# Full-width matmuls instead of pairs of half-width ones in three kinds of units of an attention kernel

## The chip, the cores and the metric

The kernel runs on one core of one Trainium2 chip. The metric is the device time in microseconds (us). TensorE (PE) multiplies, VectorE (DVE), ScalarE (ACT) and GpSimd (POOL) work on tiles, SyncE (SP) issues the DMAs.

## The reference

One transformer block on x of shape 4 x 1024 x 128, all in float32: a layer norm, 16-head attention with rotary positions and a residual, then a second layer norm, a feed-forward part with 4-bit quantised operands (352 wide) and a residual. The part that the change touches is the attention:

```python
x = x + attn(_layernorm(x))
# attn:
qkv = xn @ w_qkv                      # 128 -> 3 * 16 heads * 64
q, k, v = jnp.split(qkv, 3, axis=-1)
qr, kr = (rotate(q), rotate(k))
scores = jnp.einsum('bhid,bhjd->bhij', qr, kr) * 64 ** -0.5
probs = jax.nn.softmax(scores, axis=-1)
out = jnp.einsum('bhij,bhjd->bhid', probs, v)
return out.transpose(0, 2, 1, 3).reshape(b, n, INNER) @ w_out + b_out
```

## The kernel before

The 4 batches with 16 heads each are worked off as 32 pairs of heads (PAIRS = 32). The two heads of a pair have 64 dimensions each and together fill 128 partitions. The loop `over_pairs` runs `pair(P)` for P from -2 to 32, and each call has 8 slots (d = 0 to 7). What a slot issues on TensorE, in this order, is:

- `max_scores` (L1217): a block of the scores of the next pair, for the row maxima; 64 rows of the array by 128 columns, the two heads beside each other in the upper and lower rows.
- `scores` twice (L1156): three or four products each, of the same 64 by 128 shape.
- `max_scores` again.
- at most one or two "units" of the table UNITS: K0 to K3 (`project_kq`, keys and queries of the pair P + 2, L1197), V0 and V1 (`project_v`, values of P + 1, L1182), or O0 and O1 (`output_projection` of P - 1, L1245).
- `times_v` twice (L1169): probabilities times values, with 128 rows by 64 columns, one head in the left and one in the right half of the array.
- behind it, in some slots, B (`max_transpose`, L1225: 128 by 128), S (`softmax_sums`, L1234: 128 by 32), X or Y (transposes, 128 by 128).

In the kernel before, K, V and O units have the shape of `times_v`: each product is split in two halves of 64 columns (`for a in range(2)`), which go to partitions 0 to 63 and 64 to 127 of the same bank `ms`. A K unit is 2 matmuls of 512 moving columns, a V or O unit is 8 of 128. Each float32 matmul stands in the trace as two records of LDWEIGHTS and two of MATMUL; they are called passes below. A K unit is thus 4 records, a V or O unit 16.

All units share the one bank `ms`: `bank(...)` on L1135 makes TensorE wait until the unit before has been read out (semaphore `ms_free`). K units are read by DVE (L919, L920), V units by ACT (L665), O units by DVE (L949), B by ACT (L674), S by ACT (L682). The order on TensorE is fixed by this code; nothing is scheduled at run time. The pairs are followed by the feed-forward part (`over_groups`), where `gate_and_up` (L1304) and `down` (L1331) are full 128 by 128 matmuls; the last two O units stand among them.

Of the kernel before, what the change touches and what calls it, by code (L numbers as in the profile page):

```python
# [15 lines left out]
PART = 128  # L16
BATCH, TOKENS, D = 4, 1024, 128
HEADS, HD = 16, 64
# [10 lines left out]
CH = 512  # L29
RING = 8  # L30
STEPS = 2 * JT
HALF = TPB // 2
# [28 lines left out]
def block_program(nc, ctx, x_d, gamma_d, beta_d, wqkv_d, wout_d, bout_d, wg_d, wu_d, wd_d,  # L61
                  cos_d, sin_d, ident_d, sums_d, recips_d, out_d):
    def sb(name, shape, dt=F32):
        return ctx.enter_context(nc.sbuf_tensor(name, shape, dt))

    def sem(name):
        return ctx.enter_context(nc.semaphore(name))
# [12 lines left out]
    wqkv = sb("wqkv", [PART, 2, 3, PART])  # L80
    wout = sb("wout", [PART, D])
# [24 lines left out]
    oT = sb("oT", [PART, 2, TOKENS])  # L106
# [37 lines left out]
    ms = ctx.enter_context(nc.psum_tensor("ms", [PART, CH], F32))  # L144
# [14 lines left out]
    mx_full, mx_free, ms_full, ms_free = (sem(n) for n in ("mx_full", "mx_free", "ms_full", "ms_free"))  # L159
# [75 lines left out]
    def unit_bank(L, u):  # L235

        return (ms, po, mx[:, 0], mx[:, 1])[u] if L == 0 else ms
# [9 lines left out]
    def read_out(engine, unit):  # L247

        engine.wait_ge(ms_free, order_of[unit] + 1)
# [859 lines left out]
    def _(pe):  # L1109
        mm = nc.tensor.matmul  # L1110
# [3 lines left out]
        for c in range(2):  # L1114
            pe.wait_ge(xn_done, HALF * c + HALF)
            for t in range(HALF):
                last = nc.tensor.transpose(halves[c][:, bass.ts(t, PART)], xn[:, HALF * c + t, :], ident[:, :])
# [15 lines left out]
        def bank(unit):  # L1133

            wait(pe, ms_free, order_of[unit])  # L1135
# [37 lines left out]
        def batch(X):  # L1173
            return xnT[:, (X // PPB) * TOKENS:(X // PPB + 1) * TOKENS]

        def project_v(N, u):
            bank(("V", N, u))
            pe.wait_ge(pair_in[N % 2], 16 * (N // 2 + 1))
            for t in range(HALF):
                for a in range(2):  # L1180
                    first = PART * (HALF * u + t) + HD * a
                    last = mm(ms[HD * a:HD * a + HD, bass.ts(t, PART)], batch(N)[:, first:first + HD],  # L1182
                              wqkv[:, N % 2, 2, :], start=True, stop=True)
            last.then_inc(ms_full, 1)

        def project_kq(L, u):
            s, c = u // 2, u % 2
            if L > 0:
                bank(("K", L, u))
            if u == 0:  # L1190
                pe.wait_ge(xnT_done, 2)
                if L // PPB > 0:
                    read_out(pe, ("X", L // PPB, 1))
            pe.wait_ge(pair_in[L % 2], 16 * (L // 2 + 1))
            for a in range(2):
                cols = slice(HD * a, HD * a + HD)
                last = mm(unit_bank(L, u)[cols, :], wqkv[:, L % 2, 1 - s, cols], batch(L)[:, bass.ts(c, CH)],  # L1197
                          start=True, stop=True)
            last.then_inc(ms_full, 1)

        def max_scores(N, u):
            banks, t, half = max_unit(N, u)
# [35 lines left out]
        def output_projection(F, u):  # L1238
            bank(("O", F, u))
            pe.wait_ge(norm_done, 2 * F + u + 1)  # L1240
            pe.wait_ge(wout_in, 16 * (F + 1))
            for t in range(HALF):
                for a in range(2):
                    first = PART * (HALF * u + t) + HD * a
                    last = mm(ms[HD * a:HD * a + HD, bass.ts(t, D)], oT[:, F % 2, first:first + HD], wout[:, :],  # L1245
                              start=True, stop=True)
            last.then_inc(ms_full, 1)

        def pair(P):
            for d in range(JT):  # L1250
# [9 lines left out]
                for kind, X, u in units_at(P, d):  # L1260
                    if kind == "K":
                        project_kq(X, u)
                    if kind == "V":
                        project_v(X, u)
                    if kind == "O" and present(P):
                        output_projection(X, u)
# [72 lines left out]
        def group(g, q):  # L1339

            gate_and_up(g, (2, 3))
            if g < 2:
                output_projection(PAIRS - 1, g)
            if g == 1:
                read_out(pe, ("O", PAIRS - 1, 1))
            if g < GROUPS - 1:
                gate_and_up(g + 1, (0, 1))
            if g > 1:
                down(g - 2)
# [46 lines left out]
```

## Time and profile before

| | |
|---|---|
| median of three runs | 1539.5 us (1539.24 to 1541.53) |
| the profiled execution | 1539.5 us, its span 1537.7 us |
| PE busy | 1458.0 us (95%) |
| POOL busy | 1346.2 us (88%) |
| DVE busy | 1159.8 us (75%) |
| ACT busy | 896.4 us (58%) |
| share of PE in the chain that ended last | 87% |

The span runs from the first to the last instruction of the profiled execution; what is left of its time, 1.8 us, lies around it. Busy time of PE counts the time in which at least one matmul record is open. The ends of matmul records are modelled, so the way to read what a pass costs is the distance from its start to the start of the next.

### The profile page before, as it was taken

How to read it: one execution, taken by the hardware profiler on the slowest of the kernel's cores; microseconds unless marked ns; L12 is line 12 of the kernel's file. 1: busy time of each engine (PE TensorE's matmuls, PEld its weight loads, DVE VectorE, ACT ScalarE, POOL GpSimd, SP SyncE). 2: the span in 40 equal slices, each digit the busy share in tenths (PEclk: the TensorE clock that was granted, in tenths of full speed). 3: DMA queues.
4: the chain of work that ended last, by engine and by line, in shares of the span. 5: the costliest groups of instructions: out<-in, count | busy, mean ns of one | idle time of the engine just before them, and what ended most of it. 6: DMA issues, size and time to landing. Idle time of an engine off the chain costs nothing.

```text
span 1537.7 us, 28203 instructions
## 1 busy us (share of the span) xinstructions
PE 1458.0 (95%) x10537; PEld 771.2 (50%) x10537; DVE 1159.8 (75%) x1566; ACT 896.4 (58%) x1384; POOL 1346.2 (88%) x789
## 2 busy tenths in 40 slices
PE   4799999999999999999999999999999999997677
PEld 2345555555555455555555455555555455553455
DVE  7887777777777777777778777777777778754786
ACT  1366666666666666766566666666666656663222
POOL 3599999889889899999889899999889899975774
PEclk9899999999999999999999999999999999999898
DMA  5211121112111121111211111122112111100001
GB/s 142 48 37 49 36 50 50 41 50 49 49 45 33 45 50 35 50 41 49 49 49 45 36 43 49 36 50 48 42 50 50 45 45 33 31 25 16 7 14 35
DMA packets 69207, 67.26 MB, mean 44 GB/s; under 512 B 26512, under 2 KB 52432, under 8 KB 69072
## 3 DMA queue, kind: packets, MB, share of 16 engines
q1 hardware_dynamic: 69072, 65.46, 17.0%
q8 instruction: 85, 1.39, 0.4%
q14 instruction: 50, 0.41, 0.1%
HBM read 29.25 MB, written 2.62 MB: 21 GB/s over the span
## 4 chain that ended last, share of the span: by engine, by line
PE 87%; DVE 8%; issue 2%; ACT 2%; POOL 1%; DMA 0%; SPq 0%; ACTq 0%; DVEq 0%; POOLq 0%
PE po L1169 28%; PE st L1156 24%; PE mx L1217 11%; PE ms L1197 8%; PE ms L1234 4%; PE ms L1182 4%; PE ms L1245 4%; PE ms L1225 1%; PE mx L1304 1%; PE st L1304 1%; DVE probs L848 1%; DVE negmax L893 1%; DVE st L842 1%; POOL psum_keys L398 1%; DVE probs L1061 1%
## 5 line engine op out<-in xcount | busy, mean ns | idle before, releaser
L398 POOL TENSOR_TENSOR psum_keys<-psum_keys,probs 128x1024 f32<-128x1024 f32 x256 | 610.0, 2383 | 72.8 <-ACT probs L659 50.6
L659 ACT ACTIVATE probs<-st 128x1024 f32<-128x1024 f32 x512 | 497.5, 1028 | 122.3 <-PE st L1156 117.9
L893 DVE TENSOR_REDUCE negmax<-mx 128x2 f32<-128x1024 f32 x322 | 393.4, 1222 | 121.3 <-PE mx L1217 121.0
L1169 PE MATMUL po<-probs,v 128*64 128x512 f32 x2048 | 483.5, 593 | 0.0
L895 DVE TENSOR_REDUCE negmax<-mx 128x1 f32<-128x512 f32 x186 | 128.6, 692 | 183.4 <-PE mx L1217 183.4
L1169 PEld LDWEIGHTS po<-probs,v 128*64 128x64 f32 x2048 | 141.7, 137 | 218.9 <-issue 164.3
L1217 PE MATMUL mx<-keys_hi,queries_hi 64*128 64x512 f32 x1016 | 231.6, 452 | 13.8 <-DVE negmax L893 6.9
L1156 PE MATMUL st<-queries_lo,keys_hi 64*128 64x512 f32 x1024 | 201.9, 391 | 0.0
L1156 PE MATMUL st<-queries_hi,keys_hi 64*128 64x512 f32 x1024 | 201.7, 390 | 0.0
L1156 PE MATMUL st<-queries_hi,keys_lo 64*128 64x512 f32 x1024 | 201.7, 391 | 0.0
L1217 PEld LDWEIGHTS mx<-keys_hi,queries_hi 64*128 64x128 f32 x1016 | 95.8, 185 | 167.1 <-issue 124.8
L531 POOL TENSOR_TENSOR kq<-kq 128x1024 f32<-128x1024 f32 x62 | 147.8, 2383 | 18.0 <-DMA kq<-sin_part 17.0
L909 DVE TENSOR_REDUCE first_sum<-probs 128x512 f32<-128x1024 f32 x128 | 158.9, 1242 | 6.0 <-ACT probs L659 6.0
L674 ACT ACTIVATE max_rows<-ms,mask 128x128 fp32r<-128x128 f32 x256 | 79.3, 369 | 139.9 <-PE ms L1225 139.9
L398 POOL TENSOR_TENSOR psum_keys<-probs 128x1024 f32<-128x1024 f32 x64 | 152.6, 2384 | 7.3 <-ACT probs L659 7.2
L1197 PE MATMUL ms<-xnT,wqkv 128*64 128x512 f32 x500 | 137.6, 629 | 2.8 <-DVE sin_part L920 1.9
L897 DVE TENSOR_REDUCE negmax<-max_copy 128x1 f32<-128x512 f32 x186 | 127.7, 687 | 9.6 <-ACT max_copy L687 9.4
L687 ACT ACTIVATE max_copy<-mx 128x512 f32<-128x512 f32 x186 | 111.0, 597 | 12.6 <-PE mx L1217 0.4
L1156 PEld LDWEIGHTS st<-queries_hi,keys_hi 64*128 64x128 f32 x1024 | 96.1, 184 | 22.5
L1156 PEld LDWEIGHTS st<-queries_lo,keys_hi 64*128 64x128 f32 x1024 | 96.1, 184 | 22.1
L1156 PEld LDWEIGHTS st<-queries_hi,keys_lo 64*128 64x128 f32 x1024 | 96.6, 185 | 14.6 <-issue 2.0
L682 ACT ACTIVATE sums_kept<-ms 128x256 f32<-128x256 f32 x64 | 24.6, 384 | 122.8 <-PE ms L1234 122.8
(173 smaller groups left out, 1770.2 us busy)
## 6 DMA issues: line engine op xcount, KB each, us to landing
kq<-sin_part SPq DMA_DIRECT2D x256, 128.0 KB, 2.4
rsum<-recips SPq DMA_DIRECT2D x128, 128.0 KB, 2.9
wqkv<-in_L_attn_w_qkv_dram SPq DMA_DIRECT2D x32, 192.0 KB, 2.8
resid<-in_L_attn_x_dram SPq DMA_DIRECT2D x4, 512.0 KB, 8.1
wout<-in_L_attn_w_out_dram SPq DMA_DIRECT2D x32, 64.0 KB, 2.6
out_dram<-resid SPq DMA_DIRECT2D x8, 256.0 KB, 2.3
sums<-sums_kept SPq DMA_DIRECT2D x64, 4.0 KB
spread<-sums SPq DMA_DIRECT2D x64, 4.0 KB, 1.5
```

What stands on the lines that cost most here:

```text
L398: nc.gpsimd.tensor_tensor(psum_keys[:, c], first, probs[:, (STEPS * P + i) % RING], ALU.add)\
L531: add = nc.gpsimd.tensor_tensor(raw[s], raw[s], swp[s], ALU.add)
L659: nc.scalar.activation(probs[:, step_n % RING], st[step_n % 2][:, :], ACT.Exp, scale=SCALE)\
L687: nc.scalar.activation(max_copy[:, :], mx[:, 1], ACT.Copy).then_inc(max_copied, 1)
L893: nc.vector.tensor_reduce(out, banks[:, :], AX.X, ALU.max, negate=True).then_inc(mx_free, 1)
L895: nc.vector.tensor_reduce(out[:, 0:1], banks[:, 0], AX.X, ALU.max, negate=True).then_inc(mx_free, 1)
L897: nc.vector.tensor_reduce(out[:, 1:2], max_copy[:, :], AX.X, ALU.max, negate=True).then_inc(copy_reduced, 1)
L909: nc.vector.tensor_reduce(first_sum[:, c, a], probs[:, 0:FIRST_KEYS, a].rearrange("p r n -> p n r"), AX.X, ALU.add).then_inc(key_part, 1)
L1156: last = mm(st[step_n % 2][:, a], stationary[rows], moving[rows], start=(n == 0 and tile < 2), stop=(n == len(terms) - 1), skip_group_chec ...
L1169: last = mm(po[HD * a:HD * a + HD, :], v[:, P % 2, KEY_ORDER[jt], HD * a:HD * a + HD], probs[:, step_n % RING, a], start=(jt == 0), stop=( ...
L1197: last = mm(unit_bank(L, u)[cols, :], wqkv[:, L % 2, 1 - s, cols], batch(L)[:, bass.ts(c, CH)], start=True, stop=True)
L1217: last = mm(banks[:, a, :], queries_hi[rows, N % SETS, bass.ts(t, PART)], keys_hi[rows, N % SETS, keys], start=(half == 0), stop=True, ski ...
```

## The change

In `project_v`, `project_kq` and `output_projection` the loop over the two halves is taken out. One matmul of 128 stationary columns does what two of 64 did. A K unit becomes 1 matmul, a V or O unit 4. Operands, banks, results and semaphores stay.

```diff
@@ project_v
             for t in range(HALF):
-                for a in range(2):
-                    first = PART * (HALF * u + t) + HD * a
-                    last = mm(ms[HD * a:HD * a + HD, bass.ts(t, PART)], batch(N)[:, first:first + HD],
-                              wqkv[:, N % 2, 2, :], start=True, stop=True)
+                last = mm(ms[:, bass.ts(t, PART)], batch(N)[:, bass.ts(HALF * u + t, PART)], wqkv[:, N % 2, 2, :],
+                          start=True, stop=True)
             last.then_inc(ms_full, 1)
@@ project_kq
-            for a in range(2):
-                cols = slice(HD * a, HD * a + HD)
-                last = mm(unit_bank(L, u)[cols, :], wqkv[:, L % 2, 1 - s, cols], batch(L)[:, bass.ts(c, CH)],
-                          start=True, stop=True)
-            last.then_inc(ms_full, 1)
+            mm(unit_bank(L, u)[:, :], wqkv[:, L % 2, 1 - s, :], batch(L)[:, bass.ts(c, CH)], start=True, stop=True)\
+                .then_inc(ms_full, 1)
@@ output_projection
             for t in range(HALF):
-                for a in range(2):
-                    first = PART * (HALF * u + t) + HD * a
-                    last = mm(ms[HD * a:HD * a + HD, bass.ts(t, D)], oT[:, F % 2, first:first + HD], wout[:, :],
-                              start=True, stop=True)
+                last = mm(ms[:, bass.ts(t, D)], oT[:, F % 2, bass.ts(HALF * u + t, PART)], wout[:, :],
+                          start=True, stop=True)
             last.then_inc(ms_full, 1)
```

The instructions keep their places. Below, a row names the line, the tile that is written and the operands; its last figures are the partitions of the output (the columns of the array that are in use) by the moving columns, and x2 says that the row stands for two matmuls. First TensorE around a K unit in the steady part, before:

```order
L1156 MATMUL st<-max_rows,one_rows 128x512 x2
L1217 MATMUL mx<-keys_hi,queries_hi 128x512 x2
L1197 MATMUL ms<-xnT,wqkv 64x512 x2
L1169 MATMUL po<-probs,v 64x512 x4
L1217 MATMUL mx<-keys_hi,queries_hi 128x512 x2
```

The same place in the changed kernel, whose line numbers are a little lower:

```order
L1156 MATMUL st<-max_rows,one_rows 128x512 x2
L1212 MATMUL mx<-keys_hi,queries_hi 128x512 x2
L1193 MATMUL ms<-xnT,wqkv 128x512
L1169 MATMUL po<-probs,v 64x512 x4
L1212 MATMUL mx<-keys_hi,queries_hi 128x512 x2
```

The K unit shared its shape with the `times_v` behind it, and now does not. The second place is a slot with an O unit and a B unit, before (a V unit reads alike):

```order
L1217 MATMUL mx<-keys_hi,queries_hi 128x512 x2
L1245 MATMUL ms<-wout,oT 64x128 x8
L1169 MATMUL po<-probs,v 64x512 x4
L1225 MATMUL ms<-ident,maxcol 128x128
L1217 MATMUL mx<-keys_hi,queries_hi 128x512 x2
```

And in the changed kernel:

```order
L1212 MATMUL mx<-keys_hi,queries_hi 128x512 x2
L1238 MATMUL ms<-wout,oT 128x128 x4
L1169 MATMUL po<-probs,v 64x512 x4
L1220 MATMUL ms<-ident,maxcol 128x128
L1212 MATMUL mx<-keys_hi,queries_hi 128x512 x2
```

Here too only the shape and the number of the unit's matmuls differ, while what stands before and behind it is the same.

## Rows read from the trace of the kernel before

**Rows 1.** The page: span, busy times, and the chain by engine.

```profile
span 1537.7 us, 28203 instructions
...
PE 1458.0 (95%) x10537; PEld 771.2 (50%) x10537; DVE 1159.8 (75%) x1566; ACT 896.4 (58%) x1384; POOL 1346.2 (88%) x789
...
PE 87%; DVE 8%; issue 2%; ACT 2%; POOL 1%; DMA 0%; SPq 0%; ACTq 0%; DVEq 0%; POOLq 0%
```

**Rows 2.** Steady stretch 60 to 1400 us: busy by engine, clock, DMA.

```profile
core 0: us, PE busy (x) PEld busy (x) DVE busy (x) ACT busy (x) POOL busy (x), PEclk, DMA share, GB/s
60.00:1400.00 1340.00, 1331.26 (x9920) 690.43 (x9921) 1012.33 (x1322) 847.70 (x1257) 1241.27 (x711) 1.00 0.17 43
```

**Rows 3.** Groups of PE matmuls: records, busy us, mean ns of one, idle.

```profile
L1197 PE MATMUL ms<-xnT,wqkv 128*64 128x512 f32 x500 | 137.6, 629 | 2.8 <-DVE sin_part L920 1.9 <-ACT xnT L606 0.9
L1182 PE MATMUL ms<-wqkv,xnT 128*64 128x128 f32 x1024 | 70.8, 281 | 3.7 <-DVE sin_part L920 3.0 <-ACT v L665 0.7
L1245 PE MATMUL ms<-wout,oT 128*64 128x128 f32 x1024 | 70.0, 279 | 0.0
```

**Rows 4.** Timeline of PE around a K unit: start us, length us, what.

```profile
604.15 1.08 PE L1197 MATMUL ms<-xnT,wqkv 128*64 128x512 f32 x4
605.06 1.89 PE L1169 MATMUL po<-probs,v 128*64 128x512 f32 x8
606.87 0.50 PE L1217 MATMUL mx<-keys_hi,queries_hi 64*128 64x512 f32 x2
```

**Rows 5.** Timeline of the weight loads in the same stretch.

```profile
604.15 0.20 PEld L1197 LDWEIGHTS ms<-xnT,wqkv 128*64 128x64 f32 x4 [0.24 <-issue]
604.63 0.14 PEld L1169 LDWEIGHTS po<-probs,v 128*64 128x64 f32 x2 [0.29 <-ACT probs L659]
...
605.92 0.14 PEld L1169 LDWEIGHTS po<-probs,v 128*64 128x64 f32 x2 [0.28 <-issue]
```

**Rows 6.** Timeline of PE, then of weight loads, around a V unit.

```profile
626.92 1.09 PE L1182 MATMUL ms<-wqkv,xnT 128*64 128x128 f32 x16
627.84 1.03 PE L1169 MATMUL po<-probs,v 128*64 128x512 f32 x4
...
628.27 0.14 PEld L1169 LDWEIGHTS po<-probs,v 128*64 128x64 f32 x2 [0.29 <-issue]
```

**Rows 7.** Full-width L1304, then L1169: timeline of PE, then of loads.

```profile
1399.76 0.76 PE L1304 MATMUL mx<-wuT,xnT 128*128 128x352 f32 x2
1400.45 1.51 PE L1169 MATMUL po<-probs,v 128*64 128x512 f32 x6
...
1400.93 0.14 PEld L1169 LDWEIGHTS po<-probs,v 128*64 128x64 f32 x2 [0.28 <-issue]
```

**Rows 8.** Timeline of PE, full-width L1304 matmuls behind each other.

```profile
1490.60 0.76 PE L1304 MATMUL mx<-wuT,xnT 128*128 128x352 f32 x2
1491.20 0.86 PE L1304 MATMUL st<-wgT,xnT 128*128 128x352 f32 x2
1491.90 0.76 PE L1304 MATMUL st<-wuT,xnT 128*128 128x352 f32 x2
```

**Rows 9.** Timeline of PE, full-width passes of 128 moving columns.

```profile
1493.64 0.94 PE L1331 MATMUL po<-wdT,probs 128*128 128x128 f32 x6 [0.33 <-ACT probs L760]
1494.41 0.49 PE L1311 MATMUL ms<-ident,probs 128*128 128x128 f32 x3
1494.74 0.83 PE L1331 MATMUL po<-wdT,probs 128*128 128x128 f32 x6
...
1495.41 0.27 PE L1311 MATMUL st<-ident,probs 128*128 128x128 f32 x1
```

**Rows 10.** Waits, 120 to 1400 us: us in total, times, longest.

```profile
PEld ms L1234 <- ACT v L665: 26.1, 29, 0.9
PEld ms L1225 <- DVE sin_part L920: 25.5, 28, 0.9
PEld ms L1225 <- DVE resid L949: 24.3, 30, 0.8
PEld ms L1234 <- DVE sin_part L920: 22.7, 28, 0.8
```

## The prediction

> **What bounds the kernel now.** I read the page first. PE is busy for 95% of the span and makes up 87% of the chain that ended last; the next engine in that chain, DVE, has 8% [rows 1]. Then the busy times of the steady stretch, 60 to 1400 us: PE is busy for 1331.26 of 1340 us at a granted clock of 1.00, the 2.4 GHz level, so only 8.7 us are open there; POOL is next with 1241 us [rows 2]. Since ends of matmul records are modelled, I went on to the timeline of TensorE, where starts are measured, and asked what each kind of pass costs from start to start. Nearly everything follows without a wait, so a cost added to TensorE in this stretch is added to the time, less what falls into waits.
>
> **What the halves cost now.** The two halves of a split product don't run after each other. Around a K unit [rows 4, 5] the four records of L1197 take from 604.15 to 605.06, 0.91 us: the first two together 0.48 (the second pass begins with the loads of 604.63), the next two 0.43. Four passes of 512 columns one after the other could not fit in that: 0.43 us is what one record takes (2 x 512 columns at 2.4 GHz is 0.427). The first two records take 0.05 longer, because after a change of shape their weights (64 columns) aren't loaded ahead. So the pair is already as fast as one full-width pass could be, and the change can't win array time.
>
> **What a full-width pass costs.** In L1304, 128 by 128, a matmul of two passes of 352 columns takes 0.60 (1490.60 to 1491.20) when its weights came ahead, and 0.70 (1491.20 to 1491.90) when it had to wait and load them first [rows 8]. 0.60 is 2 x 2 x 352 columns at 2.4 GHz (0.587) and a little; for 512 columns a pass is the same 0.43. The load that isn't hidden costs 0.10 to 0.107, against 0.05 for 64 columns. With 128 moving columns, six passes of L1331 take 0.67 (1494.74 to 1495.41) when nothing is exposed, 0.112 each, and 0.77 with the first load exposed [rows 9]. Eight come to 0.77 + 2 x 0.112 = 0.99, against 0.92 for a V unit now [rows 6].
>
> **What a change of shape costs.** Before the change a unit shares the shape of `times_v`, so L1169 follows a K unit without a gap and with its weights loaded. Afterwards there is a change of shape there.
> - 128 by 128 to 128 by 64 stands in the trace in rows 7: L1304 at 1399.76, L1169 at 1400.45. That is 0.69 for two passes that take 0.60 without a change [rows 8]: 0.09. It stands three times in the whole trace, each time with 0.09 more.
> - 128 by 64 to 64 by 128, for comparison: the last two passes of L1169 begin at 605.92 and L1217 at 606.87, 0.95 for 2 x 0.43: again 0.09 [rows 4, 5].
> - And the first pass of L1169 behind a change takes 0.48 (1400.45 to 1400.93) instead of 0.43 (627.84 to 628.27 behind a V unit): 0.05 for its exposed load [rows 6, 7].
>
> The change of shape ahead of the unit (from L1217, 64 by 128) is there before and after. From that shape straight to 128 by 128 no undisturbed row exists; I take the same gap as to 128 by 64. The bounds on all changes are 0 (no drain at all) and 0.11 (0.09 with the rounding of the two starts).
> The Trainium skill states the rule for this (TensorEngine Tiling (Array Packing), Key Properties): changing the tiling mode, not just the tile, drains TensorE. The 0.09 above agrees with it.
>
> **The sum.** A K unit: 0.055 for its own load + 0.095 + 0.05 = 0.20 us. A V or O unit: 0.07 for the unit + 0.095 + 0.05 = 0.215. There are 128, 64 and 64 of them (512, 1024 and 1024 records with the twelve of L1197 that go to other banks, at 4, 16 and 16 each [rows 3]). Behind 119 K, 62 V and 62 O units stands a `times_v`; the other K and V units are in the prologue, where only the load is added, some 0.5 us. The last two O units stand between gate matmuls of 128 by 128, where two changes of shape go away, some 0.25 us each; but TensorE waits for DVE there, so I count at most 0.5 off. Together 119 x 0.20 + 124 x 0.215 + 0.5 - 0.5 = 23.8 + 26.7 = 50.5 us.
>
> **What falls into waits.** A B unit must wait until the K2 unit has been read out by DVE, an S unit until V1 has been read by ACT. In the waits table these have 0.91 us of idle loads each (25.5 / 28) and 0.90 (26.1 / 29), while their sisters behind O0 and K1, whose bank is free in time, have 0.81 [rows 10]. So 57 times TensorE really waits for 0.1 us. Between unit and B or S, TensorE now spends 0.15 us more, while the reading ends 0.05 to 0.07 later. These 0.1 us vanish: -5.5. Of the 8.7 us in which PE isn't busy in the steady stretch, waits for DVE and ACT to free the banks of the maxima, I take half to be filled, since each slot gives DVE 0.2 us more: -4.5. Bounds here: none of either, or all 14.2.
> No other engine's work grows. POOL and DVE get more air, no DMA moves, and no instruction of theirs changes place. Reading the units begins 0.05 us later in a slot of 5 us; what covers it is the rest of that slot.
> 50.5 - 5.5 - 4.5 = 40.5, on 1539.5 for the profiled execution (span 1537.7 and 1.8 around it), which is the median of the runs too: 1580, or 1581 with the rounding of the terms.
>
> **Rivals.**
> 1. *The change of shape between two 128-row shapes costs nothing behind these units*, the drain of rows 7 being special to L1304. Then only the loads stay: 119 x 0.055 + 124 x 0.07 = 15 us, if L1169's first load is hidden too, less 5 to 10 for waits: 1547. Against it: three occurrences with 0.09 and no exception.
> 2. *Loads aren't hidden between full-width passes.* Then each pass behind the first pays 0.107: K + 0.107, V and O + 7 x 0.107. 119 x 0.107 + 124 x 0.75 = 106 us on top: 1686. Rows 9 speak against it, with passes of 0.112 of which a load of 0.107 would leave nothing for 0.107 of streaming.
> The Trainium skill has a rule that would make this so (TensorE: Matmul & The Clock Gate, Part 3, What overlaps and what doesn't): a weight load overlaps with matmuls in flight only when its row group differs. Rows 8 and 9 don't agree with it, as all rows are in use there and the loads still run under the passes.
> 3. *Faster: TensorE is held by the number of its instructions in V and O units*, 16 loads and 16 matmuls in 0.92 us now [rows 6], half of that after. If each of these 32 costs 0.029 us, halving gives 124 x 0.46 = 57 us back, against 124 x 0.145 + 119 x 0.20 = 42 for changes of shape: 1525. It decides if a V or O unit falls below 0.92 - 42 / 124 = 0.58 us, which is 0.07 for each of its 8 full-width passes. Rows 9 have 0.112, just what 2 x 128 columns take at 2.4 GHz (0.107), so nothing but the columns counts there.
> 4. *No change*: rival 1 with all waits filled, 15 - 14: 1540.
>
> **How the numbers follow.** My forecast has 80%, rival 1 9%, costlier passes (rival 2 or a part of it) 5%, rival 3 3%, no change 3%. Less than 0.2% (3 us) can't be told from no change. The forecast's own ends: nothing hidden, and changes at 0.11: 119 x 0.215 + 124 x 0.23 = 54, 1593; all waits filled, with changes at 0.08 (-3.6): 50.5 - 14.2 - 3.6 = 32.7, 1572. I reach down a bit for a drain that is partly hidden: 1568 to 1593. Faster 0.03, same 0.03, slower 0.94.
>
> **What would show it.** In the timeline after: a K unit of two records, with some 0.53 + 0.52 us to the start of L1169 (now 0.91), its first pass of L1169 at 0.48; a V or O unit of 8 records that ends some 1.08 us after its start (now 0.92). B and S units with the same idle of loads in both kinds. PE records fewer by 128 x 2 + 128 x 8 = 1280. If L1169 begins 0.96 behind the start of a K unit, rival 1 is right; if passes within a V unit stand over 0.2 apart, rival 2; if near 0.06, rival 3. The forecast is wrong in its last step if the gaps are as said but the time is above 1590 (waits don't fill) or below 1570.

## The result and the profile after

| | before | after |
|---|---|---|
| median | 1539.6 us (1539.2 to 1541.5, 4 runs) | 1578.9 us (1578.4 to 1579.8, 4 runs) |
| the profiled execution | 1539.5 us, span 1537.7 | 1578.3 us, span 1576.5 |
| PE busy | 1458.0 us | 1501.7 us |
| share of PE in the chain | 87% | 89% |

The changed kernel takes 1.0253 times as long (95% interval 1.0235 to 1.0271): 39.3 us more, with 1280 matmul records fewer. The page of the changed kernel, span, busy times, chain by engine, and the matmuls of `times_v` and of the K units:

```profile
span 1576.5 us, 25643 instructions
...
PE 1501.7 (95%) x9257; PEld 786.5 (50%) x9257; DVE 1162.1 (74%) x1566; ACT 896.3 (57%) x1384; POOL 1345.7 (85%) x789
...
PE 89%; DVE 7%; issue 2%; ACT 1%; DMA 0%; SPq 0%; ACTq 0%; DVEq 0%
...
L1169 PE MATMUL po<-probs,v 128*64 128x512 f32 x2048 | 495.9, 605 | 0.0
...
L1193 PE MATMUL ms<-xnT,wqkv 128*128 128x512 f32 x250 | 145.1, 663 | 1.3 <-ACT xnT L606 0.9
```

The instructions of DVE, ACT and POOL are as many as before and as busy; only TensorE changed [rows 1]. The matmuls of L1169 themselves were not touched, and yet their busy time went from 483.5 to 495.9 us: that is the exposed load of the first pass behind each unit. The line of the page before:

```profile
L1169 PE MATMUL po<-probs,v 128*64 128x512 f32 x2048 | 483.5, 593 | 0.0
```

The steady stretch of the changed kernel, 60 to 1440 us:

```profile
core 0: us, PE busy (x) PEld busy (x) DVE busy (x) ACT busy (x) POOL busy (x), PEclk, DMA share, GB/s
60.00:1440.00 1380.00, 1373.24 (x8693) 704.02 (x8691) 1014.87 (x1322) 848.00 (x1257) 1241.14 (x712) 1.00 0.17 42
```

The granted clock is 1.00 as before, the 2.4 GHz level, and DVE's, ACT's and POOL's work is the same to 3 us [rows 2]. TensorE isn't busy for 6.8 us here instead of 8.7. Of these, 5.3 us are the same six waits for ACT's reading of a maxima bank, before and after (us in total, times, longest):

```profile
PE mx L1217 <- ACT max_copy L687: 5.3, 6, 1.0
PE mx L1212 <- ACT max_copy L687: 5.3, 6, 1.0
```

The timeline of TensorE around a K unit and, apart from it, around a V unit, first its matmuls, then the loads (start us, length us, what):

```profile
620.87 1.12 PE L1193 MATMUL ms<-xnT,wqkv 128*128 128x512 f32 x2
621.93 1.51 PE L1169 MATMUL po<-probs,v 128*64 128x512 f32 x6
...
622.41 0.14 PEld L1169 LDWEIGHTS po<-probs,v 128*64 128x64 f32 x2 [0.28 <-issue]
...
599.15 1.16 PE L1180 MATMUL ms<-wqkv,xnT 128*128 128x128 f32 x8
600.24 1.51 PE L1169 MATMUL po<-probs,v 128*64 128x512 f32 x6
...
600.73 0.14 PEld L1169 LDWEIGHTS po<-probs,v 128*64 128x64 f32 x2 [0.28 <-issue]
```

A K unit takes 1.06 us to the start of L1169 (0.91 before [rows 4]), a V unit 1.09 (0.92 [rows 6]), and the first pass of L1169 behind either 0.48 or 0.49 (0.43 [rows 6]).

### The profile page after: what moved, and what is told of

Same layout as the page of the kernel before. It is cut to its first block, busy times and chain, and to the rows that moved or that the text cites. A ratio compares the mean times of both kernels' runs of the same rounds, so it can differ in the third digit from the quotient of the medians.

```text
span 1576.5 us, 25643 instructions
## 1 busy us (share of the span) xinstructions
PE 1501.7 (95%) x9257; PEld 786.5 (50%) x9257; DVE 1162.1 (74%) x1566; ACT 896.3 (57%) x1384; POOL 1345.7 (85%) x789
## 4 chain that ended last, share of the span: by engine, by line
PE 89%; DVE 7%; issue 2%; ACT 1%; DMA 0%; SPq 0%; ACTq 0%; DVEq 0%
PE po L1169 30%; PE st L1156 24%; PE mx L1212 11%; PE ms L1193 8%; PE ms L1180 4%; PE ms L1238 4%; PE ms L1229 4%; PE ms L1220 1%; PE mx L1297 1%; PE st L1297 1%; DVE probs L848 1%; DVE st L842 1%; DVE negmax L893 1%; DVE probs L1061 0%; ACT xnT L637 0%
## 5 line engine op out<-in xcount | busy, mean ns | idle before, releaser
L1169 PE MATMUL po<-probs,v 128*64 128x512 f32 x2048 | 495.9, 605 | 0.0
L893 DVE TENSOR_REDUCE negmax<-mx 128x2 f32<-128x1024 f32 x322 | 393.3, 1222 | 129.4 <-PE mx L1212 129.2
L1169 PEld LDWEIGHTS po<-probs,v 128*64 128x64 f32 x2048 | 124.2, 136 | 256.2 <-issue 171.5
L1193 PE MATMUL ms<-xnT,wqkv 128*128 128x512 f32 x250 | 145.1, 663 | 1.3 <-ACT xnT L606 0.9
```

Source lines behind the costliest of these rows:

```text
L893: nc.vector.tensor_reduce(out, banks[:, :], AX.X, ALU.max, negate=True).then_inc(mx_free, 1)
L1169: last = mm(po[HD * a:HD * a + HD, :], v[:, P % 2, KEY_ORDER[jt], HD * a:HD * a + HD], probs[:, step_n % RING, a], start=(jt == 0), stop=( ...
L1193: mm(unit_bank(L, u)[:, :], wqkv[:, L % 2, 1 - s, :], batch(L)[:, bass.ts(c, CH)], start=True, stop=True)\
```

## The experiments

The expectations call "shape theory" what the prediction says: a change of shape costs TensorE about 0.095 us, and the next weight load stands in the open. Differences and ratios are taken against runs of the kernel before from the same occasion: their median was 1539.8 us for the first four experiments and 1540.7 us for the last four. The traces are compared with the one trace of the kernel before.

**Only the K units full-width.** The new `project_kq`, the old `project_v` and `output_projection`:

```diff
-            for a in range(2):
-                cols = slice(HD * a, HD * a + HD)
-                last = mm(unit_bank(L, u)[cols, :], wqkv[:, L % 2, 1 - s, cols], batch(L)[:, bass.ts(c, CH)],
-                          start=True, stop=True)
-            last.then_inc(ms_full, 1)
+            mm(unit_bank(L, u)[:, :], wqkv[:, L % 2, 1 - s, :], batch(L)[:, bass.ts(c, CH)], start=True, stop=True)\
+                .then_inc(ms_full, 1)
```

> Only the K units (project_kq) are full-width, V and O units stay in halves. Shape theory: the start of a K unit to the start of the L1169 behind it goes from 0.91 to 1.06 us and the first L1169 pass from 0.43 to 0.48, so 119 x 0.20 = 23.7 us more on TensorE; 28 waits of 0.1 us ahead of B units behind K2 vanish (-2.8), and about half of the other waits that the full change filled (-2.7): 1558, range 1554 to 1562. Rival, cost by full-width passes (the whole change has 256 in K units and 1024 in V and O units, so K has 1 part in 5 of 39 us): 1547. Rival, gain by fewer instructions: K units would lose 512 of 2560 records, and the time would be below 1540.

Measured: 1554.9 us, 1.0094 times the time before (1.0079 to 1.0109), 15.1 us more. The size lies with the shape theory (1558) and 3 us below its value. Those 3 us are waits that were filled; this kernel's waits of weight loads, 120 to 1400 us (us in total, times, longest):

```profile
PEld ms L1222 <- DVE sin_part L920: 22.7, 28, 0.8
...
PEld mx L1214 <- DVE negmax L893: 2.8, 4, 0.8
```

The B units behind K2 don't wait any longer (25.5 before [rows 10]), as expected. The second row is the surprise: loads of `max_scores` held by DVE's reading of a maxima bank, 4 times here (7 times in the whole change, in the same window). In the kernel before it is 31 times:

```profile
PEld mx L1217 <- DVE negmax L893: 12.2, 31, 0.8
```

**Only the V and O units full-width.** The old `project_kq`, the other two as in the change, as

```diff
-                for a in range(2):
-                    first = PART * (HALF * u + t) + HD * a
-                    last = mm(ms[HD * a:HD * a + HD, bass.ts(t, PART)], batch(N)[:, first:first + HD],
-                              wqkv[:, N % 2, 2, :], start=True, stop=True)
+                last = mm(ms[:, bass.ts(t, PART)], batch(N)[:, bass.ts(HALF * u + t, PART)], wqkv[:, N % 2, 2, :],
+                          start=True, stop=True)
```

and likewise in `output_projection`.

> Only the V and O units are full-width, K units stay in halves. Shape theory: 124 x 0.218 = 27.0 us more on TensorE, less 29 waits of 0.09 ahead of S units behind V1 (-2.6), some 2.7 of other waits and 0.85 in the tail, where the two last O units stand among 128 by 128 matmuls: 1560, range 1556 to 1565. B units behind K2 still have 0.91 us of idle loads each. Cost by full-width passes (4 parts in 5): 1571. Fewer instructions: below 1540.

Measured: 1563.3 us, ratio 1.0149 (1.0132 to 1.0166), 23.5 us more. It is 3 us above the expected 1560. K alone and V with O alone add up to 38.6 us; the whole change has 39.3. Cost by the number of full-width passes has K too low (8 us against 15.1) and V with O too high (31 against 23.5). The waits of this kernel:

```profile
PEld ms L1223 <- DVE sin_part L920: 25.5, 28, 0.9
PEld ms L1232 <- ACT v L665: 23.5, 29, 0.8
...
PEld mx L1215 <- DVE negmax L893: 11.7, 32, 0.8
```

Now the S units behind V1 wait no longer (26.1 before [rows 10]), the B units behind K2 still do, and the waits for DVE stay at 32. So it is the K units that fill the waits for DVE. By starts, the steps from `scores` over `max_scores` to the V units shrink by 5.8 us with K alone and by 1.0 us with V and O alone.

**One full-width product in the middle of a V or O unit.**

```diff
             for t in range(HALF):
+                if t == 1:
+                    last = mm(ms[:, bass.ts(t, PART)], batch(N)[:, bass.ts(HALF * u + t, PART)], wqkv[:, N % 2, 2, :],
+                              start=True, stop=True)
+                    continue
                 for a in range(2):
```

and the same in `output_projection`.

> In V and O units only the second of four products is full-width, the first, third and fourth stay in halves; K units are as before. So a unit has one quarter of the full-width passes of the changed kernel, but two changes of shape inside it instead of one behind it. Shape theory: 0.095 + 0.107 (load of 128 columns) + 0.095 + 0.053 (load of 64) = 0.35 us a unit, 124 x 0.35 = 43 us, less 2.6 for the waits ahead of S and some 3 others: 1577, range 1570 to 1585, as much as the whole change though only 256 passes are full-width. Cost by full-width passes: 39 x 256 / 1280 = 8 us, 1548.

Measured: 1581.7 us, ratio 1.0268 (1.0253 to 1.0284), 41.9 us more. With 256 full-width passes it is no faster than the whole change with 1280. The timeline of TensorE in a V unit shows why, L1186 being the halves and L1181 the full product:

```profile
603.32 0.44 PE L1186 MATMUL ms<-wqkv,xnT 128*64 128x128 f32 x4
603.69 0.49 PE L1181 MATMUL ms<-wqkv,xnT 128*128 128x128 f32 x2
604.11 0.66 PE L1186 MATMUL ms<-wqkv,xnT 128*64 128x128 f32 x8
604.59 1.46 PE L1169 MATMUL po<-probs,v 128*64 128x512 f32 x6
```

The first product in halves takes 0.37 us, the full one 0.42, the last two 0.48 together, the last of which is followed by L1169 without a change: 1.27 us where all halves take 0.92 [rows 6] and all full-width 1.09. So what costs is the change of shape with the load behind it, not the full-width pass: 0.35 us more in a unit, as expected, for two changes and one full-width product. The measured time is 5 us above the expected one. 3 us of it are the other waits, which were not filled (34 waits for DVE are left); the rest is open.

**The same work in more instructions.**

```diff
-            for a in range(2):
-                cols = slice(HD * a, HD * a + HD)
-                last = mm(unit_bank(L, u)[cols, :], wqkv[:, L % 2, 1 - s, cols], batch(L)[:, bass.ts(c, CH)],
-                          start=True, stop=True)
+            for h in range(2):
+                for a in range(2):
+                    cols = slice(HD * a, HD * a + HD)
+                    last = mm(unit_bank(L, u)[cols, bass.ts(h, QUARTER)], wqkv[:, L % 2, 1 - s, cols],
+                              batch(L)[:, CH * c + QUARTER * h:CH * c + QUARTER * h + QUARTER], start=True, stop=True)
```

> Everything in halves as before, but each K unit's matmuls are cut into two of 256 moving columns: 8 records of each kind instead of 4, same columns, same shape, no change of shape added. Shape theory: a pass of 256 columns takes 0.215, two make the 0.43 of one of 512, so the unit stays at 0.91 to 0.93 us and the time within 2 us of before: 1540, at most 1542. Theory that TensorE is held by the number of instructions (0.029 us each): 128 x 8 x 0.029 = 30 us more, 1569.

Measured: 1539.1 us, ratio 0.9994 (0.9984 to 1.0003). With twice the records in the K units the time can't be told from the time before:

```profile
610.05 1.08 PE L1198 MATMUL ms<-xnT,wqkv 128*64 128x256 f32 x8
610.96 1.03 PE L1169 MATMUL po<-probs,v 128*64 128x512 f32 x4
```

It is 0.91 us, with 8 records as with 4. So in the K units the halving of the instructions had nothing to give. This kernel does not test it for passes as short as those of a V unit; the changed kernel does, below.

**Full-width in the two last O units alone.** With the products in the old form wherever F is below the last pair:

```diff
             for t in range(HALF):
+                if F == PAIRS - 1:
+                    last = mm(ms[:, bass.ts(t, D)], oT[:, F % 2, bass.ts(HALF * u + t, PART)], wout[:, :],
+                              start=True, stop=True)
+                    continue
                 for a in range(2):
```

> The kernel before, with full-width products only in the two last O units, which stand between the 128 by 128 matmuls of the feed-forward part. Shape theory: two changes of shape go away at each, and the stretch from the last scores to the end shrinks by 0.85 us, as it did with the whole change (141.69 to 140.84): 1538.9. Rival, the gain there came from elsewhere: 1539.8. The time alone can hardly tell them apart; the trace can.

Measured: 1541.1 us, ratio 0.9999 (0.9990 to 1.0008). First the place in the kernel before, then in this one; L1245 and L1244 are the first of the two O units:

```profile
1407.54 0.76 PE L1304 MATMUL st<-wuT,xnT 128*128 128x352 f32 x2
1408.22 1.09 PE L1245 MATMUL ms<-wout,oT 128*64 128x128 f32 x16
1409.25 0.86 PE L1304 MATMUL mx<-wgT,xnT 128*128 128x352 f32 x2
1409.94 0.76 PE L1304 MATMUL mx<-wuT,xnT 128*128 128x352 f32 x2
...
1408.64 0.76 PE L1308 MATMUL st<-wuT,xnT 128*128 128x352 f32 x2
1409.23 1.05 PE L1244 MATMUL ms<-wout,oT 128*128 128x128 f32 x8
1410.12 0.76 PE L1308 MATMUL mx<-wgT,xnT 128*128 128x352 f32 x2
1410.72 0.46 PE L1308 MATMUL mx<-wuT,xnT 128*128 128x352 f32 x1
```

From the first of the four rows to the last it is 2.40 us before and 2.08 here. The two changes of shape and their loads are gone, and 0.32 us with them. But behind the second O unit TensorE waits 1.1 to 1.4 us for DVE, and at the end of the kernel the gain isn't established. From the start of the last scores to the end, the five traces with full-width last O units take 140.5, 140.7, 140.8 (the whole change), 142.1 and 142.1 us (this kernel); the four with halves there take 141.7 (before) to 142.0. Why the first group splits in two stays open, and so does whether the expected 0.85 us is there.

**B units in the shape of `times_v`.** The last O units as above, and in `max_transpose`

```diff
-            nc.tensor.transpose(ms[:, 0:PART], maxcol[:, c, :], ident[:, :]).then_inc(ms_full, 1)
+            if c == 1:
+                nc.tensor.transpose(ms[:, 0:PART], maxcol[:, c, :], ident[:, :]).then_inc(ms_full, 1)
+                return
+            for a in range(2):
+                rows = slice(HD * a, HD * a + HD)
+                last = mm(ms[rows, 0:PART], maxcol[:, c, rows], ident[:, :], start=True, stop=True)
+            last.then_inc(ms_full, 1)
```

> As tail_o, and the B units behind O0 (32 of the 64) are made of two matmuls of 64 columns, so that they share the shape of times_v and have no change of shape ahead of them, only behind. From the last L1169 pass to the next L1217 it is 0.53 + 0.26 = 0.79 us now. Shape theory: 0.43 + 0.11 + 0.205 = 0.74, so 31 x 0.04 = 1.3 us less, with the tail 2.1 us: 1537.6. Rival, the product of two passes costs more than the change of shape saved: 1539 or above.

Measured: 1539.5 us, ratio 0.9993 (0.9984 to 1.0002), which can't be told from no change. The timeline, whose first row begins three passes of 0.43 us ahead of the B unit (L1230):

```profile
639.78 1.46 PE L1169 MATMUL po<-probs,v 128*64 128x512 f32 x6
641.07 0.39 PE L1230 MATMUL ms<-ident,maxcol 128*64 128x128 f32 x4
641.38 0.50 PE L1217 MATMUL mx<-keys_hi,queries_hi 64*128 64x512 f32 x2
```

B now follows without a gap (641.07 - 639.78 = 3 x 0.43), and needs 0.31 us to the next L1217: 0.74 from the last L1169 pass, the expected number, where it was 0.79. The mechanism is there, 31 times: together these steps are 1.3 us shorter than before.

**The wait for DVE, taken away by itself.** With all units in halves; COPIED lists the units of row maxima of which ACT copies one half:

```diff
-COPIED = (0, 4, 6, 8, 12, 14)
+COPIED = (0, 2, 4, 6, 8, 12, 14)
```

> The kernel before, with unit 2 of the row maxima added to COPIED, so that DVE reads one half of it and ACT copies the other. In 26 of 62 slots with a V0 unit the second max_scores waits some 0.05 us for DVE to free the bank of unit 2 and then loads its weights in the open (0.107): 26 x 0.155 = 4.0 us, a wait that the whole change and the K units alone filled. Theory, that wait is set by the reading of unit 2 on DVE: it goes away, 1535.8. Rival, ACT's copy comes later than DVE's reading or delays an exp that TensorE needs: 1540 or above.

Measured: 1537.2 us, ratio 0.9974 (0.9964 to 0.9984). The waits of its weight loads for DVE:

```profile
PEld mx L1217 <- DVE negmax L893: 3.8, 5, 0.8
```

31 have become 5. In the traces, all steps from `scores` to `max_scores` and from there to the V units take 4.3 us less than in the kernel before, near the 4.0 expected, and 3.6 us less is the difference of the medians. ACT pays for it with work: it is busy for 868.15 instead of 847.70 us in the steady stretch [rows 2].

**All three together.**

> tail_o, the half-width B units behind O0, and unit 2 in COPIED together, all other units in halves. If all three gain as expected they add up: 0.85 + 1.3 + 4.0 = 6.1 us, 1533.7. If copying unit 2 fails, 1538 or above.

Measured: 1535.7 us (1533.8 to 1536.1), ratio 0.9962 (0.9949 to 0.9974): 5.0 us less than the kernel before, and so ahead of both kernels. The copied unit alone gave 3.6. Where the other 1.4 come from is not shown: the B units save 1.3 us in their trace, but this trace also has one of the short ends (140.5 us, against 141.7 before), and the run with B units and last O units alone could not be told from no change.

## Why the prediction was right

It said 1581, and 1578.9 was measured; a slower kernel, by 39.3 us where 41 were forecast. For each kind of step from one pass to the next I added up the distances from start to start between the first and the last scores, before and after:

```
step                                times      before      after      difference
K unit, pass to pass                  120       57.60      63.99       +6.39
K unit to times_v                     119       51.08      62.18      +11.10
V and O units, pass to pass           861      100.25     108.66       +8.41
V and O units to times_v              123       13.43      25.22      +11.79
times_v, pass to pass                 762      327.62     339.94      +12.31
times_v to B                           63       36.39      33.39       -3.00
times_v to S                           63       36.00      33.34       -2.66
max_scores to V unit                   62       22.99      20.03       -2.96
scores to max_scores                  251       68.50      66.12       -2.38
max_scores to K unit                  120       39.53      39.83       +0.30
max_scores to O unit                   60       19.19      19.34       +0.15
the whole stretch                             1342.17    1381.79      +39.62
```

- **The halves ran beside each other.** Right: a full-width unit gives no array time back. Within a V unit the full-width passes of the changed kernel start 0.112 us apart, where the pairs of halves start 0.109 apart. The sign of rival 3 (held by the number of instructions) was 0.06 and that of rival 2 (each load in the open) over 0.2; both fall by this. Twice the instructions in the K units changed nothing either.
- **The change of shape.** Forecast 0.095 us behind a unit and 0.05 for the first load of L1169, from the three places in which L1304, 128 by 128, stood ahead of a 128 by 64 shape (once L1169, twice a last O unit). Behind K, V and O units it was the same: 11.10 / 119 = 0.093, 11.79 / 123 = 0.096, and 12.31 / 242 = 0.051 (119 + 123 units). Rival 1, no gap there, falls. The prediction had no row for the change from L1217, 64 by 128, straight to 128 by 128 and took it to cost as much as to 128 by 64: it did, to 0.003 us (39.53 / 120 = 0.329, 39.83 / 120 = 0.332). By the rule of the Trainium skill that a change of the tiling mode drains TensorE (TensorEngine Tiling (Array Packing), Key Properties), each of these should cost; the 242 gaps agree.
- **The unit's own load.** Forecast 0.055 for K, measured 6.39 / 120 = 0.053; for V and O 0.07, measured 8.41 / 123 = 0.068, of which 0.053 is the load and the rest the 0.0025 that each of the six passes behind the first takes longer.
- **The sum** of what TensorE has more to do was 50.5, and came out as 6.39 + 11.10 + 8.41 + 11.79 + 12.31 = 50.0 us.
- **The waits.** B and S: forecast 5.5, measured 5.66, each in the kernel in which its own unit was made longer. Other waits: I took half of the 8.7 us in which TensorE isn't busy (4.5), and 2.96 + 2.38 = 5.34 went. That the size came out is luck, as both reasons given for it fail. First, those 8.7 us could not have given it: 5.3 of them, the six waits for ACT, are still there after the change, and the open time fell by 1.9 us alone. Most of what went is in short waits of 0.05 us that the busy time of TensorE covers, with a weight load behind each (last section). Second, I gave each unit the same share ("each slot gives DVE 0.2 us more"), while the two half-changes show that the K units fill nearly all of it (5.8 us) and V and O units little (1.0). The expectations for these kernels, which went by the same even share, were off by 3 us, up and down, and the one for the product in the middle by 5.
- **The tail.** Forecast 0 to 0.5 us less, 0.25 at each of the two last O units. At the first of them it is 0.32 less. The trace after ends 0.85 earlier, which I took for these changes of shape; the traces of the other kernels show ends from 140.5 to 142.1 us with the same two units, so what reaches the end of the kernel stays open.

## What to carry to other kernels

In this kernel two column tiles side by side cost the array no more than one full-width matmul (0.109 us against 0.112 for a pass of 128 columns, 0.43 for 512 in a K unit in halves), so what decides between the two forms is their neighbours: a unit should have the shape of what follows or precedes it. Count the changes of shape, not the instructions; here one was worth 0.09 us and one exposed weight load (0.05 us for 64 columns, 0.1 for 128). Where an engine is 99% busy, look for its short waits too: they can cost more than they show. Here the copy of one more half by ACT took most of them away.

## What the runs showed that was not expected

A wait of 0.05 us of TensorE cost it about 0.155. The timeline of the kernel before, at a second `max_scores` that waits for DVE's reading of the bank (L893), in order of time:

```profile
581.10 1.18 DVE L893 TENSOR_REDUCE negmax<-mx 128x2 f32<-128x1024 f32 x1
...
582.06 0.40 PE L1156 MATMUL st<-max_rows,one_rows 64*128 64x512 f32 x2
...
582.33 0.19 PEld L1217 LDWEIGHTS mx<-keys_hi,queries_hi 64*128 64x128 f32 x2 [0.31 <-DVE negmax L893]
582.33 0.50 PE L1217 MATMUL mx<-keys_hi,queries_hi 64*128 64x512 f32 x2
...
582.76 0.53 PEld L1182 LDWEIGHTS ms<-wqkv,xnT 128*64 128x64 f32 x10 [0.24 <-issue]
```

And the same place in the changed kernel:

```profile
598.61 0.39 PE L1156 MATMUL st<-max_rows,one_rows 64*128 64x512 f32 x2
598.68 0.19 PEld L1212 LDWEIGHTS mx<-keys_hi,queries_hi 64*128 64x128 f32 x2
...
598.84 0.39 PE L1212 MATMUL mx<-keys_hi,queries_hi 64*128 64x512 f32 x2
599.15 0.97 PEld L1180 LDWEIGHTS ms<-wqkv,xnT 128*128 128x128 f32 x8 [0.28 <-issue]
```

Before, DVE is done at 582.28 and L1217 begins at 582.33, 0.27 us behind the last pass of the scores instead of 0.23. Its load of 128 columns begins only then, and stands in the open: from there to the V unit it is 0.43 us, where it is 0.31 in the changed kernel, whose load (598.68) went under the scores. 27 of the 62 slots with such a V unit are like this in the kernel before, and none after. On average they have 0.276 us to `max_scores` and 0.431 from there to the V unit, the other 35 have 0.230 and 0.325. So such a wait costs its length and the load behind it, 0.046 + 0.106 = 0.152 us. With a change of shape the load is exposed as well, and both prices are in the sum above.
